# Picked blocks' row numbers turned once per set and read by DMA, and the comparison ahead of the sort in the head

**Profiler page.** How to read it: one execution, slowest core, us unless ns; L and a number is a source line. 1 busy time by engine, 2 the same in 40 slices (tenths; PEclk the granted TensorE clock), 3 DMA queues, 4 the chain that set the end, 5 groups by cost and what they waited for, 6 DMA issues and landing times. The chain is left out here.

```text
span 3761.6 us, 76168 instructions
## 1 busy us (share of the span) xinstructions
PE 3026.2 (80%) x18148; PEld 2227.3 (59%) x18148; DVE 2974.2 (79%) x7157; ACT 2694.1 (72%) x8044; POOL 2664.8 (71%) x2786
## 2 busy tenths in 40 slices
PE   5566688457889987787888888888888888888887
PEld 4444466345566653455666666666666666666666
DVE  4568998877788767765888888888888888888885
ACT  3555667455666667655888888888888888888883
POOL 0577777877777767764777777777777777777771
PEclk9999999999555579867999999999999999999996
DMA  3333444233333311113111111111111111111111
GB/s 91 71 69 71 79 102 98 52 62 60 58 69 74 69 36 25 22 29 73 29 29 26 29 29 29 26 29 29 26 29 29 27 27 29 29 26 29 29 26 22
DMA packets 308798, 168.50 MB, mean 45 GB/s; under 512 B 154256, under 2 KB 300120, under 8 KB 308584
## 3 DMA queue, kind: packets, MB, share of 16 engines
q1 hardware_dynamic: 220520, 120.87, 12.7%
q0 software_dynamic: 88064, 45.26, 9.7%
HBM read 133.33 MB, written 32.55 MB: 44 GB/s over the span
## 5 line engine op out<-in xcount | busy, mean ns | idle before, releaser
L877 POOL DMA_INDIRECT gat<-nodes,gidx x1568 | 1480.2, 944 | 524.8 <-issue 456.8
L1402 PE MATMUL ps_w<-w2s,hT 128*128 128x256 f32 x6272 | 1420.8, 379 | 2.5 <-DVE prod L2011 2.5
L1402 PEld LDWEIGHTS ps_w<-w2s,hT 128*128 128x128 f32 x6272 | 1192.1, 190 | 203.6 <-issue 3.1
L864 POOL DMA_INDIRECT gat<-msgs,sh_sb x592 | 584.0, 987 | 312.0 <-issue 174.4
L864 POOL DMA_INDIRECT red<-msgs,sh_sb x592 | 595.1, 1005 | 186.1 <-issue 174.6
L2017 DVE TENSOR_REDUCE red<-prod 128x192 f32<-128x1536 f32 x392 | 683.0, 1742 | 0.2
L1088 ACT ACTIVATE hT<-ps_h 128x512 f32<-128x512 f32 x784 | 425.5, 595 | 246.7 <-PE ps_h L1391 226.1
L1108 ACT ACTIVATE junk<-iota_sb,nrel 128x128 f32<-128x128 f32 x1568 | 497.2, 392 | 0.1
L975 ACT ACTIVATE comb<-ps_w,wgt 128x32 f32<-128x32 f32 x1184 | 239.9, 288 | 287.0 <-PE ps_w L1196 285.0
L1099 ACT ACTIVATE coef<-gat,sh_sb 128x32 f32<-128x32 f32 x1568 | 417.3, 344 | 0.0
L995 ACT ACTIVATE same<-sh_sb 128x256 f32<-128x256 f32 x888 | 379.0, 514 | 6.8 <-DVE sh_sb L1700 6.1
(11 more groups left out here) (225 smaller groups left out, 4112.2 us busy)
## 6 DMA issues: line engine op xcount, KB each, us to landing
hT<-rel_rows SPq DMA_DIRECT2D x296, 128.0 KB
hs<-es_split SPq DMA_DIRECT2D x294, 96.0 KB
gat<-nodes,gidx POOLq DMA_INDIRECT x1568, 2.4
msgs<-comb SPq DMA_DIRECT2D x296, 64.0 KB
gat<-msgs,sh_sb POOLq DMA_INDIRECT x592
red<-msgs,sh_sb POOLq DMA_INDIRECT x592
es_split<-es_b SPq DMA_DIRECT2D x147, 64.0 KB
es_sb<-es SPq DMA_DIRECT2D x49, 128.0 KB
```

Of the source, the lines that this page charges most:

```text
L864: nc.gpsimd.indirect_dma_start(out=pulled[q][:, t, :], out_offset=None, in_=msgs[g], in_offset=bass.IndirectOffsetOnAxis(ap=pull_i[g % 2][ ...
L877: nc.gpsimd.indirect_dma_start(out=gat[:, q, t, :], out_offset=None, in_=table, in_offset=bass.IndirectOffsetOnAxis(ap=gidx[:, q, t:t + 1] ...
L1402: last = nc.tensor.matmul(ps_w[:, at, t % 2 * HID:(t % 2 + 1) * HID], hT[:, k % 2, c, t * P:(t + 1) * P], w2s[:, c, :], start=(c == 0), st ...
```

**Old kernel.**

- median of 3 runs: 3759.13 us (3755.8 to 3760.09)
- profiled execution: 3763.37 us, span 3761.6 us
- busy, share of the span: PE 80%, DVE 79%, ACT 72%, POOL 71%
- first pull of GpSimd starts: 123.63 us
- PE busy of 200 us, granted clock, from 400 us: 155.8 us, 1.00
- PE busy of 200 us, granted clock, from 1000 us: 173.4 us, 0.52
- POOL busy of 200 us, from 400 and from 1000 us: 153.1 and 151.5 us

**Task.**

```python
# layer 0: rows of x at dst, times the edge's weight, summed over src (unsorted)
gathered = x[dst] * edge_weight[:, None]
x = layernorm(x + segment_sum(gathered, src, 12500))

# layer 1: a small network per edge gives an 8x8x4 weight, rows of x at src, summed over dst
h = relu(edge_scalars @ (w1 / sqrt(8))) * sqrt(2)
w = (h @ (w2 / sqrt(256))).reshape(E, 4, 8, 8)
edge_features = ...   # products of x[src], edge_attr_4 and w
x = layernorm(x + segment_sum(edge_features, dst, 12500) / sqrt(E / N))
```

**Change tried.** After a set's last sort step its row numbers and stretches are turned once, 128 columns to a transpose, copied out by ScalarE, stored by SyncE in `hrows`, and read for each picked block by two DMAs that broadcast 4 columns of 128 to all partitions, into two buffers each. The broadcast transposes of each block and ScalarE's copy go away, the comparison and the mask read SBUF. The estimate `HPE` goes from 3.8 to 3.0, which moves the steps at which picked blocks are taken. In the head, VectorE makes the comparison of a step (`one_hot(a)`) before the step's sort tasks, for all steps but the first.

```diff
 HSTART = SIZES[0] + 4
-HCOST, HPE = (3.3, 3.8), 3.8
+HCOST, HPE = (3.3, 3.8), 3.0
 
...
     rel_rows = nc.dram_tensor("rel_rows", [-(-NA * T // P) * P, P], BF16, kind="Internal").ap()
+    hrows = [nc.dram_tensor(f"hrows{q}", [2 * hcols(q), P], BF16, kind="Internal").ap() for q in range(len(HSIZES))]
     es_split = nc.dram_tensor("es_split", [NSPLIT * BASIS, EP], BF16, kind="Internal").ap()
...
         hone = late(SB // 2).bitcast(BF16)
-        hseg = late(SB // 2).bitcast(BF16)
+        junk_v, red_v = junk[:, :, :].rearrange("p t n -> p (t n)"), red[:, :, :, :].rearrange("p t c w -> p (t c w)")
+        far_end = (PULLS - SLOTS) * T * D
+        hids = [junk_v[:, b * SB // 2:(b + 1) * SB // 2].bitcast(BF16) for b in range(2)]
+        hseg = [late(SB // 2).bitcast(BF16), red_v[:, far_end:far_end + SB // 2].bitcast(BF16)]
         hmasked = late(SB)
...
         hkey_ps, hpay_ps, hmsg_ps = ps_w[:, 1, :], ps_w[:, 3, :], ps_h[:, 1, 0:T * D].rearrange("p (t f) -> p t f", t=T)
-        hrow_ps = ps_w[:, 1, 0:SB // 2].bitcast(BF16)
-        hseg_ps = ps_h[:, 1, SB // 2:SB].bitcast(BF16)
+        hturn_ps = ps_h[:, 1, SB // 2:SB].bitcast(BF16)
         key_ps0 = ps_w[:, 2, :].rearrange("p (t e) -> p t e", t=T)
...
                     .then_inc(s_row[a % SLOTS], 16)
+
+            def hrows_out(q):
+
+                eng.wait_ge(s_rowt, len(row_sets) + q + 1)
+                for m, turned_m in enumerate((hrow[q], hwin[q])):
+                    eng.dma_start(hrows[q][m * hcols(q):(m + 1) * hcols(q), :].rearrange("(c h) n -> c (h n)", h=hhalves(q)),
+                                  turned_m).then_inc(s_rowout, 16)
+
+            def hrow_in(h):
+
+                q, u = hgroup(h), h - HBEGIN[hgroup(h)]
+                eng.wait_ge(s_rowout, 16 * len(row_sets) + 32 * (q + 1))
+                if h >= 2:
+                    eng.wait_ge(s_hmasked, h - 1)
+                for m, target in enumerate((hids, hseg)):
+                    at = m * hcols(q) + u * T
+                    eng.dma_start(target[h % 2], hrows[q][at:at + T, :].rearrange("c n -> (c n)").unsqueeze(0)
+                                  .to_broadcast([P, SB])).then_inc(s_hrowin[h % 2], 16)
 
...
                         row(a)
+                for q in range(len(HSIZES)):
+                    if i == HSTEP[(q, "rel")] + 2:
+                        hrows_out(q)
+                if i + 2 in HTAKES:
+                    hrow_in(HTAKES.index(i + 2))
                 for n in pieces(i):
...
 
-            def hseg_out(h):
-
-                eng.wait_ge(s_hrow, h + 1)
-                if h > 0:
-                    eng.wait_ge(s_hmasked, h)
-                nc.scalar.activation(hseg, hseg_ps, ACT.Copy).then_inc(s_hseg, 1)
+            def hturned_out(q):
+
+                eng.wait_ge(s_rowps, len(row_sets) + q + 1)
+                nc.scalar.activation(hrow[q], hturn_ps[:, 0:hcols(q)], ACT.Copy)
+                nc.scalar.activation(hwin[q], hturn_ps[:, hcols(q):2 * hcols(q)], ACT.Copy).then_inc(s_rowt, 1)
 
...
                     split(n % U, n // U)
-                if i + 2 in HTAKES:
-                    hseg_out(HTAKES.index(i + 2))
+                for q in range(len(HSIZES)):
+                    if i == HSTEP[(q, "rel")] + 1:
+                        hturned_out(q)
                 for a in range(made(max(i - 1, 0)), made(i)):
...
 
-            rows_out, picked, joined, folded = [0], [0], [0], [0]
+            staged, picked, joined, folded = [0], [0], [0], [0]
 
...
                     eng.wait_ge(s_rowt, len(row_sets))
-                    if rows_out[0]:
-                        eng.wait_ge(s_hone, rows_out[0])
                     if picked[0]:
...
 
-            def hrows(h):
-
-                q = hgroup(h)
-                eng.wait_ge(s_hsort, max(HDONE[q], folded[0]))
-                if h > 0:
-                    eng.wait_ge(s_hone, h)
-                    eng.wait_ge(s_hseg, h)
+            def hturn(q):
+
+                eng.wait_ge(s_hsort, HDONE[q])
                 if joined[0]:
                     eng.wait_ge(s_hmsg, joined[0])
-                for t in range(T):
-                    at = hcolumn(h, t)
-                    nc.tensor.transpose(hrow_ps[:, t * P:(t + 1) * P], hrow[q][:, at:at + 1].to_broadcast([P, P]),
-                                        identb[:, :])
-                    last = nc.tensor.transpose(hseg_ps[:, t * P:(t + 1) * P], hwin[q][:, at:at + 1].to_broadcast([P, P]),
-                                               identb[:, :])
-                last.then_inc(s_hrow, 1)
-                rows_out[0] = h + 1
+                for m, v in enumerate((hrow[q], hwin[q])):
+                    for c in range(hhalves(q)):
+                        at = m * hcols(q) + c * P
+                        last = nc.tensor.transpose(hturn_ps[:, at:at + P], v[:, c * P:(c + 1) * P], identb[:, :])
+                last.then_inc(s_rowps, 1)
+                staged[0] = q + 1
 
...
                 eng.wait_ge(s_hmasked, h + 1)
-                eng.wait_ge(s_hseg, rows_out[0])
+                eng.wait_ge(s_rowt, len(row_sets) + staged[0])
                 if h > 0:
...
                 hfold(i)
-                if i + 2 in HTAKES:
-                    hrows(HTAKES.index(i + 2))
+                for q in range(len(HSIZES)):
+                    if i == HSTEP[(q, "rel")] + 1:
+                        hturn(q)
                 for a in range(made(max(i - 1, 0)), min(made(i), NA)):
...
 
-                eng.wait_ge(s_hrow, h + 1)
+                eng.wait_ge(s_hrowin[h % 2], 32 * (h // 2) + 32)
                 eng.wait_ge(s_pattern, 5)
                 if h > 0:
                     eng.wait_ge(s_hpick, h)
-                V.tensor_scalar(hone, hrow_ps, hid, None, ALU.is_equal).then_inc(s_hone, 1)
+                V.tensor_scalar(hone, hids[h % 2], hid, None, ALU.is_equal).then_inc(s_hone, 1)
 
             def hmask_segments(h):
 
                 eng.wait_ge(s_hpick, h + 1)
-                eng.wait_ge(s_hseg, h + 1)
                 if h > 0:
                     eng.wait_ge(s_hmps, h)
-                V.scalar_tensor_tensor(hmasked, hseg, vcol[:, :], hpay_ps, ALU.is_equal, ALU.mult).then_inc(s_hmasked, 1)
+                V.scalar_tensor_tensor(hmasked, hseg[h % 2], vcol[:, :], hpay_ps, ALU.is_equal, ALU.mult).then_inc(s_hmasked, 1)
 
...
             for a in range(made(0)):
+                if a > 0:
+                    one_hot(a)
                 if a < SIZES[0]:
                     for task in sort_names(0):
                         if SORT_STEP[0][task] == a:
                             sort(0, task)
-                one_hot(a)
+                if a == 0:
+                    one_hot(a)
                 if a == SIZES[0] // 2:
```

More of the change, by code:

```diff
@@ L512, in gnn_kernel @@
             sem, ("s_hx", "s_hxs", "s_hbuilt", "s_hsort", "s_hfold", "s_hkept"))
-        s_hrow, s_hone, s_hpick, s_hseg, s_hmasked, s_hmps, s_hmsg = map(
-            sem, ("s_hrow", "s_hone", "s_hpick", "s_hseg", "s_hmasked", "s_hmps", "s_hmsg"))
+        s_hone, s_hpick, s_hmasked, s_hmps, s_hmsg = map(sem, ("s_hone", "s_hpick", "s_hmasked", "s_hmps", "s_hmsg"))
         s_stored = [sem(f"s_stored{q}") for q in range(SLOTS)]
@@ L538, in gnn_kernel @@
         s_xwin = [sem(f"s_xwin{q}") for q in range(SLOTS)]
+        s_hrowin = [sem(f"s_hrowin{b}") for b in range(2)]
         s_row = [sem(f"s_row{q}") for q in range(SLOTS)]
```

**Predicted.** The prediction took GpSimd's pulls to bound the first layer, with the head ahead of them on the path and the second layer untouched. Its sum was 3759 - 18 (head) - 4 (middle) = 3737 us, range 3714 to 3755 us.

**Outcome.** The edit cost 0.62% of the run time.

The changed kernel takes 3781.62 us (median; 3777.93 to 3788.76) against 3759.13 us before: slower by 22.5 us, ratio 1.0062 with a 95% interval of 1.0047 to 1.0078. Its profiled execution has a span of 3783.6 us, 22.0 us over that of before. The forecast was 3737 us.

The account below looks back on a forecast made before the run.

Parts of the forecast that it names:

- The head: Before the first pull: comparing ahead of the sort's exchanges saves 1.4 us at each of 13 folds, 18 us.
- The middle: Mid first layer: work taken off TensorE and ScalarE ran beside busy GpSimd; may give back 4 of 20 us.
- GpSimd paces the whole layer: First layer: GpSimd sets the pace with 1,184 indirect pulls, each about 1.0 us plus 0.3 us of issue.
- The way to the other side: Picked blocks: added reads land late, 0.4 us lost at each of 96 blocks, ending at 3775 us; slower had chance 0.08.

**Why the prediction was wrong.**

It forecast 3737 us (3714 to 3755 us), and the kernel took 3781.62 us, 22.5 us more than before. The main cause: without the broadcast transposes TensorE's granted clock stays near 1.2 GHz in the last part of the first layer (0.57 on average from 1350 to 1600 us, where it was 0.92), and there TensorE is on the path. The same kernel with the transposes back on TensorE, their results unread, was granted 0.82 in that stretch and took 3740.03 us, where the kernel before took 3767.47 us beside it.

- *The head: the comparison first saves 1.4 us at each of 13 folds, 18 us, and GpSimd starts the whole layer earlier.* Right in kind, and somewhat larger. The idle time at these folds fell from 35.8 to 14.8 us, and GpSimd started 23.2 us earlier. With only the comparison moved the kernel took 3741.85 us against 3767.47 us, 25.6 us less.
- *The middle: what TensorE and ScalarE lose is beside a busy GpSimd, and may give back 4 of the 20 us that GpSimd waits for the scatter.* This step failed. GpSimd's waits for the scatter went from 22.9 to 62.1 us. The step took a matmul that is left out for one that saves its time or nothing; it left out that the clock at which all the other matmuls run could fall with it. Its price for the transposes was also about twice too high, 1.5 us per block: it added the busy times of two sets that run interleaved, and the eight together keep TensorE busy for 0.83 us (79.5 us over 96 blocks of the kernel before). With the rows by DMA and the head as before the kernel took 3808.91 us against 3767.47 us, 41.4 us more.
- *GpSimd paces the whole layer.* It does until about 1500 us, but for some 10 us at the start of the last group. Where picked blocks are taken at every step, the loop between VectorE and TensorE is the other limit: one step of it took 6.27 us in the changed kernel, against 5.0 us of GpSimd's four pulls, because scatter, join and pick take 4.47 us at 1.2 GHz where they took 2.53 us at 2.4 GHz. GpSimd stands only from 1515 us on, some 150 us behind the point where the clock had risen before and now does not, since it may first run up to 8 blocks ahead of the scatter.
- *The way to the other side: the added reads land late at each block.* The outcome lay on that side, somewhat beyond its 3775 us, but not for that reason. VectorE stood 10.4 us for reads in 320 us of the changed kernel. With the transposes back on TensorE it stood 20.2 us for them and was over 40 us faster.
- *The change of the estimate `HPE`* had no part in it: it does not move the picked blocks, as the step function of the kernel returns the same 96 steps with 3.0 as with 3.8.

In the profile before there was a sign, though no proof. From 1000 to 1200 us the clock was 0.52 with TensorE busy for 173.4 of 200 us, and from 1350 to 1550 us it was 0.92 and more with TensorE busy for 147.1 of 200 us: the clock rose where picked blocks, with their transposes, came at every step. But the one-hot picks of the 296 blocks end there as well (none after 1350 us), and from 400 to 600 us the clock was 1.00 before any picked block was taken. So only the version with the transposes put back shows that they hold the clock up in that stretch.

The Trainium skill, in "TensorE: Matmul & The Clock Gate", Part 1, knows two clocks of TensorE, 1.2 and 2.4 GHz, of which a busy engine is granted the higher. The two levels fit the durations here: eight matmuls of the join took 1.92 us at a granted clock of 0.50 and 1.08 us at 1.00. But a TensorE that the profile has busy for 44.74 of 50 us was granted 0.50, so the clock and the profile's busy time do not go together here. The Trainium skill, in "TensorE: Matmul & The Clock Gate", Part 4, says, with a time taken from one kernel, that the higher clock does not engage for TensorE's transpose mode. Among the other matmuls of this kernel the measurement is otherwise: with the transposes put back and nothing else altered, the stretch from 1400 to 1450 us went from 0.60 to 0.97.

**What to carry to other kernels.**

Before work is taken off TensorE, read the granted clock of the stretches where it is on the path: work that looks idle there may be what keeps the rest at 2.4 GHz, and here some 40 us hung on transposes that kept TensorE busy for 0.8 us per block. Where one engine runs ahead of the others by several buffers, look for the cause of its stall as far back as that lead reaches, not where it starts to wait. And when a change has two independent parts, forecast and time them one by one: the gain of 25.6 us in the head was hidden under a loss of 41.4 us.

**What the runs showed of the hardware.**

Transposes whose results nobody reads lifted the granted clock from 0.57 to 0.82 over 250 us and made the kernel over 40 us faster, and the clock did not follow the busy time of TensorE: 0.50 at 44.74 busy us of 50, 0.92 at 37.44. What it is in the transposes that lifts it was not tried, so that stays open. The added reads, 128 KB to all partitions twice per block, raised the DMA share from 1350 to 1600 us from 0.15 to 0.38 and left GpSimd's pulls as they were: 1010 ns each in one of their two groups, 1007 ns before.
